# Graph network on one core: V's halves, q and k transposes and one output unit's low part in another order and place

## What was changed

On TensorE, q's transposes move between K's two halves, k's into V's first half; V's second half moves behind the scores, its two passes around the first transposes of the probabilities, and the filler products there go. On ScalarE the copies follow that order. On VectorE, two of c1's weighing blocks and one low part move behind the scores or later, the low part of Wo's third unit moves to GpSimd, and the cast and the edge mask move behind the scaling of the attended heads. `prob` and `probT` get buffers of their own.

```diff
-POOL_LOWS = [U_G2 + 2, U_G2 + 3]
+POOL_LOWS = [U_WO + 2, U_G2 + 2, U_G2 + 3]
...
-        qT, kT, prob, probT = (part(A0 + 3 * D + i * H0 * P, H0 * P).rearrange("p (h n) -> p h n", h=H0)
-                               for i in range(4))
+        qT, kT = (part(A0 + 3 * D + i * H0 * P, H0 * P).rearrange("p (h n) -> p h n", h=H0) for i in range(2))
+        prob, probT = hidT, h_nat[:, :].rearrange("p (h n) -> p h n", h=H0)
...
@@ GpSimd
+            subtract_late(U_WO + 2)
             for n in range(LAYERS, LAYERS + 4):
                 reciprocal_deviation(n)
-            for u in POOL_LOWS:
+            for u in range(U_G2 + 2, U_G2 + 4):
+                subtract_late(u)
...
@@ TensorE
-            project(U_K, A[2:4], actT, KC, "k_proj", "bqkv", D, ready=halves_of_actT(3))
...
-            def between(half):
+            def transposed_q(half):
                 if half == 0:
                     pe.wait_ge(sem("q_nat"), 2)
                     head_transposes(q_nat, T, "qT_psum")
-                    pe.wait_ge(sem("k_nat"), 2)
-                    head_transposes(k_nat, A[0:2], "kT_psum")
-            late_project(U_V, G, (act_high, act_low), "v_proj", "bqkv", 2 * D, more=between)
+            project(U_K, A[2:4], actT, KC, "k_proj", "bqkv", D, ready=halves_of_actT(3), more=transposed_q)
...
+            values(0, ["high"], range(HC))
+            pe.wait_ge(sem("k_nat"), 2)
+            head_transposes(k_nat, A[0:2], "kT_psum")
+            values(0, ["high"], range(HC, KC))
+            values(0, ["low"])
+            value_row(0)
             for b in range(2):
                 pe.wait_ge(sem("qT"), b + 1)
                 pe.wait_ge(sem("kT"), b + 1)
...
-            pe.wait_ge(sem("v_nat"), 2)
-            for b in range(2):
-                keep_warm(G[0], 2 * W_PROB if b == 0 else W_PROB // 2)
-                pe.wait_ge(sem("prob"), b + 1)
-                for h in range(4 * b, 4 * b + 4):
-                    mm = pe.transpose(T[b][:, (h % 4) * P:(h % 4 + 1) * P], prob[:, h, :], ident[:, :])
-                mm.then_inc(sem("probT_psum"), 1)
-                if b == 0:
-                    pe.wait_ge(sem("score_shift"), 2)
-                    first_rows(A[2:4], "bo", 0, HALF)
+            values(1, ["high"])
+            prob_transposes(0)
+            values(1, ["low"])
+            value_row(1)
+            prob_transposes(1)
+            pe.wait_ge(sem("score_shift"), 2)
+            first_rows(A[2:4], "bo", 0, HALF)
             for b in range(2):
                 pe.wait_ge(sem("probT"), b + 1)
+                pe.wait_ge(sem("v_nat"), b + 1)
...
@@ ScalarE
+            copy_k(0)
+            copy_heads(qT, T, "qT")
+            copy_k(1)
+            late_high(U_WO)
+            copy_heads(kT, A[0:2], "kT")
+            late_high(U_WO + 1)
+            copy_v(0)
+            late_high(U_WO + 2)
+            exponential(0)
+            exponential(1)
+            copy_prob(0)
+            copy_v(1)
+            copy_prob(1)
             high_copies(0, G, hid_high, "attnT_psum", "attnT_high")
...
@@ VectorE
-            weigh("c1", U_C1, range(KC + 1, 2 * KC))
-            for u in range(U_WO, U_WO + 2):
-                late_low(u)
+            weigh("c1", U_C1, range(KC + 1, KC + 4))
+            late_low(U_WO)
             for b in range(2):
                 v.wait_ge(sem("scores"), b + 1)
...
             step(v.reciprocal(small[:, 32:40], small[:, 24:32]))
-            late_low(U_WO + 2)
-            v.tensor_copy(identb[:, :], ident[:, :]).then_inc(sem("identb"), 1)
+            late_low(U_WO + 1)
...
-            edge_mask(mask1, cnt)
             for b in range(2):
                 v.wait_ge(sem("attn_psum"), b + 1)
...
+            v.tensor_copy(identb[:, :], ident[:, :]).then_inc(sem("identb"), 1)
+            edge_mask(mask1, cnt)
             low_copies(0, G, hid_high, hid_low, "attnT_high", "attnT_low")
...
-            weigh("c2", U_C2, range(1))
-            block_end(A[2:4], "out_proj", LAYERS, range(1, 3))
+            weigh("c1", U_C1, range(KC + 4, 2 * KC))
+            block_end(A[2:4], "out_proj", LAYERS, range(0, 2))
             v.wait_ge(sem("x_ready"), 2)
-            weigh("c2", U_C2, range(3, 7))
+            weigh("c2", U_C2, range(2, 6))
...
-            attention(1, "c1", False, in_logits=(U_G1 + 2,), weighed_in_logits=range(7, 9))
-            weigh("c2", U_C2, range(9, 2 * KC))
+            attention(1, "c1", False, in_logits=(U_G1 + 2,), weighed_in_logits=range(6, 8))
+            weigh("c2", U_C2, range(8, 2 * KC))
```

More of the change, by code:

```diff
@@ L435, in _, with subtract_late @@
                 subtract_high(l + 1, 1)
-            for n in range(LAYERS, LAYERS + 4):
-                reciprocal_deviation(n)
-            for u in POOL_LOWS:
+            def subtract_late(u):
                 pool.wait_ge(sem("late_high"), LATE.index(u) + 1)
@@ L442, in _ @@
                                    ).then_inc(sem("pool_late_low"), 1)
+            subtract_late(U_WO + 2)
+            for n in range(LAYERS, LAYERS + 4):
+                reciprocal_deviation(n)
+            for u in range(U_G2 + 2, U_G2 + 4):
+                subtract_late(u)
             for n in range(LAYERS + 4, LAYERS + 6):
@@ L748, in between, with values, value_row, prob_transposes @@
                     head_transposes(q_nat, T, "qT_psum")
-                    pe.wait_ge(sem("k_nat"), 2)
-                    head_transposes(k_nat, A[0:2], "kT_psum")
-            late_project(U_V, G, (act_high, act_low), "v_proj", "bqkv", 2 * D, more=between)
+            project(U_K, A[2:4], actT, KC, "k_proj", "bqkv", D, ready=halves_of_actT(3), more=transposed_q)
+            def values(half, passes, ks=None):
+                return late_products(U_V, G[half], (act_high, act_low), KC, half, HALF, passes, ks=ks)
+            def value_row(half):
+                add_row(G[half], "bqkv", 2 * D + half * HALF, HALF).then_inc(sem("v_proj"), 1)
+            def prob_transposes(b):
+                pe.wait_ge(sem("prob"), b + 1)
+                for h in range(4 * b, 4 * b + 4):
+                    mm = pe.transpose(T[b][:, (h % 4) * P:(h % 4 + 1) * P], prob[:, h, :], ident[:, :])
+                mm.then_inc(sem("probT_psum"), 1)
+            values(0, ["high"], range(HC))
[4 more added lines that the diff above has]
+            value_row(0)
             for b in range(2):
@@ L1130, in _, with copy_k, copy_v, copy_heads @@
                 late_high(u)
-            for half in range(2):
+            def copy_k(half):
                 act.wait_ge(sem("k_proj"), half + 1)
                 act.copy(k_nat[:, half * HALF:(half + 1) * HALF], A[2 + half][:, 0:HALF]).then_inc(sem("k_nat"), 1)
[L1134 to L1145, removed]
+            def copy_v(half):
                 act.wait_ge(sem("v_proj"), half + 1)
                 act.copy(v_nat[:, half * HALF:(half + 1) * HALF], G[half][:, 0:HALF]).then_inc(sem("v_nat"), 1)
-            for b in range(2):
+            def copy_heads(dst, banks, name):
+                for b in range(2):
+                    act.wait_ge(sem(name + "_psum"), b + 1)
+                    act.copy(dst[0:DH, 4 * b:4 * b + 4, :].rearrange("p h n -> p (h n)"), banks[b][0:DH, :]
+                             ).then_inc(sem(name), 1)
+            def exponential(b):
                 act.wait_ge(sem("score_shift"), b + 1)
@@ L1151, in _, with copy_prob @@
                 act.activation(pb, pb, ACT.Exp).then_inc(sem("prob"), 1)
[L1152 to L1155, removed]
+            def copy_prob(b):
+                act.wait_ge(sem("probT_psum"), b + 1)
+                act.copy(probT[:, 4 * b:4 * b + 4, :].rearrange("p h n -> p (h n)"), T[b][:, :]
+                         ).then_inc(sem("probT"), 1)
+            copy_k(0)
[11 more added lines that the diff above has]
+            copy_prob(1)
             high_copies(0, G, hid_high, "attnT_psum", "attnT_high")
```

## The computation

```
for l in range(3):                       # message passing layers
    ...
    nodes = h + nodes
qkv = nodes @ Wqkv.T + bqkv
q, k, v = jnp.split(qkv, 3, axis=-1)     # 8 heads of 96
q = q.reshape(n, H, DH) * DH ** (-0.5)
scores = jnp.einsum('nhd,mhd->hnm', q, k)
probs  = jax.nn.softmax(scores, axis=-1)
attn   = jnp.einsum('hnm,mhd->nhd', probs, v).reshape(n, D)
return nodes + attn @ Wo.T + bo
# then x = layernorm(x + that), followed by three attention convolutions over the edges
```

## Where the time went without the edit

| | |
|---|---|
| median of 3 runs | 247.41 us (246.53 to 248.05) |
| profiled execution, its own time | 246.92 us |
| its span in the profile | 245.1 us |
| PE busy | 234.1 us (95%) |
| DVE busy | 202.3 us (83%) |
| ACT busy | 137.8 us (56%) |
| POOL busy | 35.6 us (15%) |
| chain that ended last | PE 48%, DVE 22%, issue 17%, ACT 6%, POOL 5% |

### Its profile

One profiled execution on the slowest core, in us unless ns is written; L12 is line 12 of the kernel. 1 busy time (PEld: TensorE's weight loads), 2 busy tenths in 40 slices (PEclk: granted clock), 3 DMA queues, 4 the chain that ended last, 5 costly groups with the idle time before them and its releaser, 6 DMA issues.

```text
span 245.1 us, 3552 instructions
## 1 busy us (share of the span) xinstructions
PE 234.1 (95%) x1306; PEld 187.4 (76%) x1306; DVE 202.3 (83%) x415; ACT 137.8 (56%) x209; POOL 35.6 (15%) x34
## 2 busy tenths in 40 slices
PE   7999999999999999999998999989999999999990
PEld 3567997799879987985795959956665579999880
DVE  0898997869986998799999789979976578879674
ACT  4287686779973989315573844773356333861200
POOL 4000000650065006500000000000000000092000
PEclk9999999999999999999999999999999999999997
DMA  7999999896979399999819754063063005700001
GB/s 250 406 337 394 366 420 417 349 362 227 396 302 338 133 360 420 410 416 406 342 51 408 315 196 192 0 231 134 0 261 128 0 0 193 323 0 4 0 0 64
DMA packets 12609, 58.53 MB, mean 239 GB/s; under 512 B 2663, under 2 KB 3114, under 8 KB 12458
## 3 DMA queue, kind: packets, MB, share of 16 engines
q1 hardware_dynamic: 12562, 58.30, 61.5%
q10 hardware_dynamic: 30, 0.00, 0.0%
HBM read 57.83 MB, written 0.47 MB: 238 GB/s over the span
## 4 chain that ended last, share of the span: by engine, by line
PE 48%; DVE 22%; issue 17%; ACT 6%; POOL 5%; DVEq 0%; POOLq 0%
PE bank L479 10%; DVE nodes L1501 5%; PE bank L452 4%; PE bank L517 3%; PE bank L519 3%; POOL lows L428 3%; DVE highs L1533 3%; PE bank L917 3%; PE bank L667 3%; PE bank L521 3%; PE bank L657 3%; PE bank L655 3%; DVE stats L1366 2%; ACT act_parts L1101 2%; DVE norm L1382 2%
## 5 line engine op out<-in xcount | busy, mean ns | idle before, releaser
L1354 DVE TENSOR_TENSOR lows<-ring,highs 128x1536 fp32r<-128x1536 f32 x24 | 47.5, 2010 | 0.7 <-ACT highs L1025 0.6
L1025 ACT CAST highs<-ring 128x1536 fp32r<-128x1536 f32 x30 | 42.9, 1482 | 5.6 <-DMA ring<-in_stream 5.6
L422 POOL TENSOR_TENSOR rstd<-mv,mhalf 128x1 f32<-128x1 f32 x9 | 5.0, 551 | 196.1 <-DVE mv L1373 196.1
L655 PE MATMUL bank<-highs,act_parts 128*128 128x384 f32 x96 | 32.9, 343 | 0.1
L657 PE MATMUL bank<-lows,act_parts 128*128 128x384 f32 x96 | 32.3, 336 | 0.0
L452 PE MATMUL bank<-warm 128*128 128x512 bf16 x92 | 24.7, 404 | 1.3 <-POOL warm L403 1.3
L479 PE MATMUL bank<-ring,actT 128*128 128x384 f32 x72 | 25.0, 496 | 0.0
L428 POOL TENSOR_TENSOR lows<-ring,highs 128x1536 fp32r<-128x1536 f32 x6 | 20.8, 3474 | 9.3 <-DVE act_parts L1472 5.6
L479 PEld LDWEIGHTS bank<-ring,actT 128*128 128x128 f32 x72 | 13.4, 193 | 9.4 <-issue 1.6
L667 PE MATMUL bank<-highs,act_parts 128*128 128x384 f32 x108 | 20.4, 338 | 0.0
L667 PEld LDWEIGHTS bank<-highs,act_parts 128*128 128x128 f32 x108 | 18.7, 188 | 0.3 <-issue 0.3
(11 more groups left out here) (261 smaller groups left out, 484.2 us busy)
## 6 DMA issues: line engine op xcount, KB each, us to landing
ring<-in_stream SPq DMA_DIRECT2D x65, 768.0 KB, 7.1
ring<-in_edge SPq DMA_DIRECT2D x2, 768.0 KB, 8.6
region<-in_att SPq DMA_DIRECT2D x1, 1024.0 KB, 4.5
att_c<-in_att SPq DMA_DIRECT2D x1, 768.0 KB, 8.8
pair<-in_att SPq DMA_DIRECT2D x1, 768.0 KB, 8.4
region<-in_att SPq DMA_DIRECT2D x1, 768.0 KB, 6.4
ring<-in_edge SPq DMA_DIRECT2D x1, 640.0 KB, 10.9
x<-in_x SPq DMA_DIRECT2D x1, 384.0 KB, 3.1
```

Source lines behind the costliest of these rows:

```text
L655: pe.matmul(bank_[:, 0:HALF], high, highs_r[:, b:b + HALF], start=opens and k == 0, stop=True, skip_group_check=True)
L1025: act.copy(highs_r[:, u], ring[:, u]).then_inc(sem("weight_high"), 1)
L1354: v.tensor_tensor(lows_r[:, u], ring[:, u], highs_r[:, u].bitcast(F32), ALU.subtract).then_inc(sem("weight_low"), 1)
```

## Measured

The kernel now needs 0.53% less time.

| | before | after |
|---|---|---|
| median of 20 runs each | 247.06 us (246.53 to 249.15) | 245.69 us (244.86 to 249.61) |
| ratio of after to before, 95% interval | | 0.9947 [0.9923, 0.9971] |
| profiled execution, its span | 245.1 us | 243.9 us |

The kernel became 0.5% faster: 1.3 us by the ratio (0.0053 x 247.06). One run of after, 249.61 us at a mean granted clock of 0.983, is left out of the ratio as slow. Of the other nineteen, sixteen lie between 244.9 and 246.9 us; three, at a mean granted clock of 0.987 to 0.988, took 248.1 to 248.3 us and pull the ratio up.

A forecast was written before the change was run, and what follows sets the result against it. The prediction took VectorE to bound the kernel in the attention stage, with TensorE nearly full. A 3.4 us gain at the scaling, less 0.9 and 0.4 us returned, gave 2.1 us net, so 245.3 us, range 243.8 to 246.9.

The forecast's parts named there:

- VectorE bounds the stage, and relieving it moves the bound to TensorE: Attention stage: 4.1 us leave VectorE's path, TensorE then ends last, scaling of attended heads moves from 134.34 to about 130.9 us.
- 0.9 us back at the block end: Ahead of the block end: two weighing blocks in place of one, then cast and mask, return 0.9 us of the gain.
- 0.4 us back at the second convolution: Ahead of the second convolution's rows: weighing, one block longer, passes VectorE's 0.30 us of idle and returns about 0.4 us.
- The sum: Whole kernel: 3.4 - 0.9 - 0.4 = 2.1 us net gain, so 245.3 us.
- The chance: Whole kernel: 0.37 faster by over 1%, 0.58 within 1%, 0.05 slower by over 1%.
- The way to a slower kernel: Path to the scaling: GpSimd's subtraction holds VectorE off for its whole 3.47 us, giving 248.8 us; slower by over 1%: 0.05.

## Afterwards

### Why the prediction was right, and what it mis-sized

**The main cause.** The kernel is 1.3 us faster (ratio 0.9947) because the scaling of the attended heads starts 3.3 us earlier, as VectorE has less to do ahead of it and TensorE does the scores ahead of V's second half. It is not more because 0.96 us is handed back at the block end (the addition of the output projection to x) and 0.87 us at the second convolution, whose first product on TensorE waits for c2's weighing vectors. At each of the two places VectorE has one weighing block (two products, 0.96 us) more to do than before. Counted from VectorE's addition ahead of the stage, 3.30 - 0.96 - 0.87 = 1.47 us of the gain are left, and the end of the trace shows 1.5 us. With a c2 block left out of the changed kernel, the end came 0.9 us earlier; with a c1 block ahead of the block end left out as well, the block end came 0.92 us and the end another 0.9 us earlier.

**VectorE bounds the stage, and relieving it moves the bound to TensorE (right).** The forecast took 4.1 us (1.88 + 1.76 + 0.48) off VectorE and found that TensorE would then end last and give 3.4 us. The trace gives 3.3 us, VectorE waits 0.58 us for TensorE at the scaling, and the chain runs over TensorE from there back to 105 us. Neither part would have done it. With VectorE's and GpSimd's part alone, VectorE idled 3.87 us ahead of the scores and the time was within the uncertainty of the kernel before (ratio 1.0014, 0.9980 to 1.0048). With TensorE's and ScalarE's part alone, VectorE came to the scores as late as ever; the time was 0.5% longer, since TensorE, idle for 2.58 us without its filler products, came back at its lower clock and held the scaling up by 1.03 us.

**0.9 us back at the block end (right).** Two blocks in place of one, and the cast and the mask, stand ahead of the addition of the output projection. It measured 0.96 us, and the 0.67 us that VectorE used to wait there is gone. The rows named for it give a little less, 0.94 + 0.48 - 0.67 = 0.75 us; the addition of c1's vectors, 0.18 us, also came to stand there and was not in the sum. What the cast and the mask cost by themselves no run shows.

**0.4 us back at the second convolution (the step that was mis-sized).** The forecast set the longer weighing against the 0.30 us that VectorE idled ahead of the convolution's rows, and so counted a part of the block only; by its own rows that part is 0.94 - 0.30 = 0.6 us, and not 0.4. But TensorE waits for c2's weighing vectors themselves before its first product with them. Before, they stood at 178.15 us and TensorE was ready at 178.28 us: a slack of 0.13 us, not 0.30 us. After, TensorE waited 0.82 us for them, and 0.87 us was lost, nearly the block's whole 0.96 us. The row that carried the price was the one of the engine that waited, and the forecast had read the one beside it.

**The sum.** 3.4 - 0.9 - 0.4 = 2.1 us was forecast, 245.3 us; 3.3 - 0.96 - 0.87 = 1.5 us by the trace, 1.3 us by the runs, 245.69 us. The time came closer to the forecast than the gain did, and that is partly luck: the forecast counted from 247.41 us, the median of three runs before, and twenty runs gave 247.06 us. The chance leaned rightly to a change within 1%.

**The way to a slower kernel (did not happen).** The forecast gave 0.05 to a slower kernel, by GpSimd's subtraction holding VectorE off for its 3.47 us, and named no reason why it would not. It did run beside VectorE for 3.50 us, from 125.54 us. But VectorE then had reductions and subtractions of the scores to do, which took 0.68 to 0.69 us as before, and its own subtraction of 1.76 us began at 128.92 us, 0.12 us before GpSimd's ended. With that unit back on VectorE the scaling started 0.9 us later and, counted from the same addition, the trace ended 0.6 us later; the times (ratios 0.9950 and 0.9947) don't resolve that.

### What to carry to other kernels

When two engines hand work to each other through a stage, count what each can bring forward by itself and take the smaller number; here neither engine's part shortened the time without the other's. A piece of work that is moved off the path has a price at its new place: look up there which engine waits for its result, and read the slack from the start of that engine's next instruction against the time at which the result stood. When filler products on TensorE are replaced by real ones, see that the real ones cover the same wait; here a wait of 2.58 us that they left open was followed by 4 us at a granted clock of 0.54 to 0.60.

### What the runs showed of the hardware

- TensorE's clock. In the kernel with TensorE's and ScalarE's part alone, TensorE was idle for 2.58 us, having lost the fillers, and then ran at a granted clock of 0.54 and 0.60 in the next two stretches of 2 us, near its lower level of 1.2 GHz; six products took 2.27 us instead of 1.29 us, and from 134 us the clock was 1.00 again. In the changed kernel the same stretch held 1.00 throughout. The Trainium skill, "TensorE: Matmul & The Clock Gate", section "What's actually happening", says that a monitor sets the clock by how busy the engine was of late, with two levels, 1.2 and 2.4 GHz; this trace agrees. Three runs of the changed kernel at a mean clock of 0.987 to 0.988 took 248.1 to 248.3 us, and six of that other kernel's ten runs had 0.984 to 0.986; whether the clock fell at the same place in those three is open, since no trace of them was kept.
- GpSimd beside VectorE. The same pair of engines behaves in two ways in one trace. The timeline of the changed kernel, in the message passing layers:

```profile
68.47 3.46 POOL L428 TENSOR_TENSOR lows<-ring,highs 128x1536 fp32r<-128x1536 f32 x1
...
69.98 3.58 DVE L1390 TENSOR_TENSOR lows<-ring,highs 128x1536 fp32r<-128x1536 f32 x1
...
102.12 2.42 DVE L1390 TENSOR_TENSOR lows<-ring,highs 128x1536 fp32r<-128x1536 f32 x1
```

  and in the attention:

```profile
125.54 3.50 POOL L439 TENSOR_TENSOR highs<-ring,lows 128x1536 fp32r<-128x1536 f32 x1 [22.61 <-ACT lows L1141]
...
125.78 0.68 DVE L1585 TENSOR_REDUCE small<-bank 128x4 f32<-128x512 f32 x1
...
126.50 0.69 DVE L1586 TENSOR_TENSOR hidT<-bank,small 128x512 f32<-128x512 f32 x1
```

  Beside GpSimd, a subtraction of two ring-sized operands on VectorE took 3.58 us where it takes 1.76 us alone, 1.82 us more; the two ran side by side for 1.95 us. The one at 102.12 us ran 0.81 us beside GpSimd's subtraction from 99.45 to 102.93 us, and took 0.66 us more than alone. So VectorE's subtractions lost most of the time of the overlap (1.82 of 1.95 us, 0.66 of 0.81 us), while the work on the scores was not slowed (0.68 to 0.69 us, as with that unit back on VectorE). The Trainium skill, "GPSIMD Engine Reference", section "1. Specifications", names contention between the two for VectorE's instructions with two SBUF inputs, among others; the rows agree with it. In this kernel, which work stands beside GpSimd's thus decides what moving a unit there costs.
